# Routing in fewer steps, the last rows' statistics on ScalarE, and gathered rows waited for one by one

## What was changed

- The statistics of the last four row tiles: the addition of the residual also sums each row; ScalarE makes the mean and squares the row with a sum; GpSimd takes the variance from there. VectorE transposes tile 12's remainder ahead of the last normalisation.
- The chosen expert is marked in three steps (mask times 4, 3, 2, 1, maximum, comparison) in place of seven.
- The rank of a token takes one matmul in place of sixteen; the tiles before it are counted by four shifted additions on GpSimd.
- The weight is split into high and low part before it is placed, so GpSimd has two placing products in place of three, and they start one step earlier.
- Each gathered slot has its own semaphore, in place of one for a pair.
- GpSimd splits the third expert's first weights ahead of the last rows' deviations, in place of behind them. `UP_STEPS` holds the steps (1, 3), as before.

```diff
+        hot_order = keep.put("hot_order", [P, NE], F32)
+        weight_split = keep.put("weight_split", [P, 2, NT], F32R)
+        tile_counts = late.put("tile_counts", [P, 2, NT // 2 + NT, NE], F32)
...
-            for n in range(NT):
-                mm = pe.matmul(banks[0][:, 0:NT * NE], (ones_r if n else before_r)[:, :],
-                               hot_pad[:, NT - 1 - n:2 * NT - 1 - n, :].rearrange("p t e -> p (t e)"),
-                               start=(n == 0), stop=(n == NT - 1))
-            mm.then_inc(s_rank, 1)
-            pe.wait_ge(s_placed, 3)
+            pe.matmul(banks[0][:, 0:NT * NE], before_r[:, :], hot, start=True, stop=True).then_inc(s_rank, 1)
+            pe.wait_ge(s_placed, 2)
...
-                pe.wait_ge(s_rows[s // 2], 16 * len(PAIRS[s // 2]))
+                pe.wait_ge(s_rows[s], 16)
...
+            def row_squares(n):
+                act.wait_ge(s_side_dve, done("OP_rest", T0 + n))
+                act.activation(y_mean[:, n, 0:1], y_sum[:, n:n + 1], ACT.Copy, scale=-1.0 / D).then_inc(s_lmean, 1)
+                act.activation(y_mean[:, n, 1:2], y_sum[:, n:n + 1], ACT.Copy, scale=-D ** -1.5).then_inc(s_lmean, 1)
+                act.wait_ge(s_lmean, 2 * n + 2)
+                act.activation(res[:, 0, :], x1_row(T0 + n), ACT.Square, scale=D ** -0.5, bias=y_mean[:, n, 1:2],
+                               accum_out=y_mom[:, n, 2:3]).then_inc(s_lsq, 1)
...
-            for job in plan.tail[1 + QT:]:
+            act.wait_ge(s_x1[(T0 - NX) % NX], x1_count(T0 - NX))
+            for n in range(QT - 1):
+                row_squares(n)
+            take(("x1t", T0))
+            row_squares(QT - 1)
+            for job in plan.tail[2 + QT:]:
                 take(job)
...
-            for t in range(T0, NT):
+            take(("OP_rest", T0))
+            for t in range(T0 + 1, NT):
                 take(("OP_rest", t))
-                moments(t)
-                if t > T0:
-                    normalise(t - 1)
-            normalise(NT - 1)
+                last_normalise(t - 1)
+            take(("x1t", T0))
+            last_normalise(NT - 1)
...
-            step(dve.tensor_copy(hot_pad[:, NT - 1:, 0], route[:, EQ, :, 0]))
-            step(dve.tensor_scalar(taken, route[:, EQ, :, 0], -1.0, 1.0, ALU.mult, ALU.add))
-            for j in range(1, NE):
-                step(dve.tensor_tensor(hot_pad[:, NT - 1:, j], route[:, EQ, :, j], taken, ALU.mult))
-                if j < NE - 1:
-                    step(dve.tensor_tensor(taken, taken, hot_f[:, :, j], ALU.subtract))
+            step(dve.tensor_tensor(rt(POS), rt(EQ), hot_order[:, :].unsqueeze(1).to_broadcast([P, NT, NE]), ALU.mult))
+            step(dve.tensor_reduce(taken, rt(POS), AX_X, ALU.max))
+            step(dve.tensor_tensor(hot_pad[:, NT - 1:, :], rt(POS), taken.unsqueeze(2).to_broadcast([P, NT, NE]), ALU.is_equal))
...
+            step(dve.tensor_copy(weight_split[:, 0, :], weight))
+            step(dve.tensor_tensor(weight_split[:, 1, :], weight, weight_split[:, 0, :].bitcast(F32), ALU.subtract))
             dve.wait_ge(s_counts, 1)
+            step(dve.tensor_copy(tile_counts[:, 0, NT // 2:, :], banks[1][:, 0:NT * NE].rearrange("p (t e) -> p t e", e=NE)))
...
+            dve.wait_ge(s_before, 4)
+            step(dve.tensor_tensor(rt(POS), rt(POS), tile_counts[:, 0, NT // 2 - 1:NT // 2 + NT - 1, :], ALU.add))
...
+            split_up(0, NUPS)
             for t in range(T0, NT):
                 inverse_deviation(t)
-            for e in range(NUPS, NE):
+            for e in range(NUPS + 1, NE):
                 split_up(0, e)
...
+            for n in range(4):
+                a, b, back = n % 2, (n + 1) % 2, NT // 2 - 2 ** n
+                if n:
+                    pool.wait_ge(s_before, n)
+                    pool.wait_ge(s_route, R_COUNT + 1)
+                pool.tensor_tensor(tile_counts[:, b, NT // 2:, :], tile_counts[:, a, NT // 2:, :],
+                                   tile_counts[:, a, back:back + NT, :], ALU.add).then_inc(s_before, 1)
+            pool.wait_ge(s_route, R_PLACE)
+            for n in range(2):
+                pool.tensor_tensor(placed[:, :, 1 + n, :], inside[:, :, 0:SW],
+                                   weight_split[:, n, :].bitcast(F32).unsqueeze(2).to_broadcast([P, NT, SW]),
+                                   ALU.mult).then_inc(s_placed, 1)
...
-                    bounds_check=NT * P - 1, oob_is_err=False).then_inc(s_rows[s // 2], 16)
+                    bounds_check=NT * P - 1, oob_is_err=False).then_inc(s_rows[s], 16)
```

More of the change, by code:

```diff
@@ L57 @@
 VLAG, NP = 4, 3
+UP_STEPS = (1, 3)
 DOWN_WITH = {2: (0,), 3: (1,), 4: (2,), 5: (3,), 6: (4,), 7: (5,), 8: (6,), 9: (7,)}
@@ L66 @@
 EQ, DIFF, EXPD, MAX, POS, TILES, TMP, W, FULL, PAST = range(10)
-R_DIFF, R_HOT, R_LANE = 3, 10, 28
+R_DIFF, R_HOT, R_COUNT, R_PLACE, R_LANE = 3, 6, 11, 27, 28
 R_ROWS = R_LANE + QT + 1
@@ L398, in build @@
         s_var, s_rstd = semaphore("variance_guarded"), semaphore("rstd_done")
+        s_lmean, s_lsq = semaphore("last_rows_mean"), semaphore("last_rows_squares")
         s_route = semaphore("routing_step")
@@ L404, in build @@
         s_downraw = [semaphore(f"down_raw_loaded{n}") for n in range(NDS)]
-        s_rows = [semaphore(f"rows_gathered{n}") for n in range(NPAIR)]
+        s_zeros = semaphore("tile_counts_padded")
+        s_before = semaphore("earlier_tiles_counted")
+        s_rows = [semaphore(f"rows_gathered{n}") for n in range(NS)]
         s_uphi, s_uplo, s_uplo_dve = semaphore("up_hi"), semaphore("up_lo_by_pool"), semaphore("up_lo_by_dve")
@@ L557, in sync @@
                     store_x1(plan.normal_at[u])
-                if u < U and u // PER_GROUP == NG - 1 and u % PER_GROUP in (1, 3):
-                    load_up(0, u % PER_GROUP // 2 + NUPS)
+                if u < U and u // PER_GROUP == NG - 1 and u % PER_GROUP in UP_STEPS:
+                    load_up(0, UP_STEPS.index(u % PER_GROUP) + NUPS)
                 while stacks:
@@ L760, in tensor @@
             pe.wait_ge(s_counting, 1)
-            pe.matmul(banks[1][:, 0:NT * NE], ones_r[:, :], hot_pad[:, NT - 1:, :].rearrange("p t e -> p (t e)"),
-                      start=True, stop=True).then_inc(s_counts, 1)
-            for n in range(NT):
-                mm = pe.matmul(banks[0][:, 0:NT * NE], (ones_r if n else before_r)[:, :],
-                               hot_pad[:, NT - 1 - n:2 * NT - 1 - n, :].rearrange("p t e -> p (t e)"),
-                               start=(n == 0), stop=(n == NT - 1))
-            mm.then_inc(s_rank, 1)
-            pe.wait_ge(s_placed, 3)
+            hot = hot_pad[:, NT - 1:, :].rearrange("p t e -> p (t e)")
+            pe.matmul(banks[1][:, 0:NT * NE], ones_r[:, :], hot, start=True, stop=True).then_inc(s_counts, 1)
+            pe.matmul(banks[0][:, 0:NT * NE], before_r[:, :], hot, start=True, stop=True).then_inc(s_rank, 1)
+            pe.wait_ge(s_placed, 2)
             for t in range(NT):
@@ L981, in scalar @@
                     unit_exp(u)
-                    if u // PER_GROUP == NG - 1 and u % PER_GROUP in (1, 3):
-                        split_up(0, u % PER_GROUP // 2)
+                    if u // PER_GROUP == NG - 1 and u % PER_GROUP in UP_STEPS:
+                        split_up(0, UP_STEPS.index(u % PER_GROUP))
             head_copied(NB * NH - 1)
             head_values(NB * NH - 1)
-            for job in plan.after_loop + plan.tail[0:1 + QT]:
+            def row_squares(n):
[5 more added lines that the diff above has]
+                               accum_out=y_mom[:, n, 2:3]).then_inc(s_lsq, 1)
+            for job in plan.after_loop + plan.tail[0:1]:
                 take(job)
@@ L1128, in take @@
                         dve.wait_ge(s_side, done("x1t", t - NX))
-                    lo = dve.tensor_tensor(x1_row(t), bank[:, :], residual(t), ALU.add)
+                    if kind == "OP_rest":
+                        lo = dve.tensor_tensor_reduce(out=x1_row(t), in0=bank[:, :], in1=residual(t), scale=1.0, scalar=0.0,
+                                                      op0=ALU.add, op1=ALU.add, accum_out=y_sum[:, t - T0:t - T0 + 1])
+                    else:
+                        lo = dve.tensor_tensor(x1_row(t), bank[:, :], residual(t), ALU.add)
                 elif kind == "x1t":
@@ L1139, in moments @@
             def moments(t):
-                dve.wait_ge(s_side_dve, done("OP_rest" if t >= T0 else "OP", t))
+                dve.wait_ge(s_side_dve, done("OP", t))
                 dve.bn_stats(stats[:, t % 2, :], x1_row(t)).then_inc(s_st, 1)
@@ L1203, in vector, with last_normalise @@
                 take(job)
-            for t in range(T0, NT):
-                take(("OP_rest", t))
-                moments(t)
-                if t > T0:
-                    normalise(t - 1)
-            normalise(NT - 1)
-            for job in plan.tail[1 + QT:]:
+            def last_normalise(t):
+                dve.wait_ge(s_rstd, t + 1)
```

(40 more changed lines are left out.)

## The computation

```python
x = _layernorm(x + _L0_attn_ref(x, Wq, bq, Wk, bk, Wv, bv, Wo, bo))
logits = x @ Wr + br
probs = softmax(logits); top_w, top_idx = top_k(probs, 1)
g = einsum('td,edf->tef', x, Wg); u = einsum('td,edf->tef', x, Wu)
y = einsum('tef,efd->ted', silu(g) * u, Wd)
out = take_along_axis(y, top_idx) * top_w
x = _layernorm(x + out)
```

## Where the time went without the edit

| what | value |
|---|---|
| time, median of 3 (lowest, highest) | 1245.37 us (1242.51, 1249.0) |
| the profiled execution: its own time, its span | 1246.4 us, 1244.6 us |
| busy in the span: TensorE, VectorE, ScalarE, GpSimd | 93%, 62%, 46%, 25% |
| mean granted TensorE clock, share of full | 0.974 |
| TensorE matmul 128x512 (L588) before 470 us, behind 476 us | 0.40 us, 0.63 us |
| statistics of one last row tile, VectorE (L1141 and L1143) | 0.70 us and 0.18 us |
| square with sum of one row tile, ScalarE, at the end of the kernel (L1032) | 723 ns and 186 ns |
| lane tables of the listing, VectorE (L1261), four in line | 506.82 to 511.03 us |
| 24 expert products of the first pair, of the second | 3.89 us, 2.88 us |

### Its profile

One profiled execution on the slowest core, in us unless ns is written; L12 is line 12 of the kernel. 1 busy time (PEld: TensorE's weight loads), 2 busy tenths in 40 slices (PEclk: granted clock), 3 DMA queues, 4 the chain that ended last, 5 costly groups with the idle time before them and its releaser, 6 DMA issues.

```text
span 1244.6 us, 27816 instructions
## 1 busy us (share of the span) xinstructions
PE 1163.5 (93%) x8697; PEld 1060.8 (85%) x8697; DVE 768.8 (62%) x1978; ACT 567.9 (46%) x1395; POOL 307.7 (25%) x443
## 2 busy tenths in 40 slices
PE   6998999999999986499999999999999999999994
PEld 5887888888898875498899899889989988998993
DVE  3666778677767775456545664664566366546664
ACT  3676766676767672143232332333233233323354
POOL 5400211201020123433302320331133033113336
PEclk9999999999999997599999999999999999999997
DMA  8222224222322230352223132222312231331202
GB/s 274 65 51 66 68 73 117 53 54 77 94 63 75 67 105 34 109 154 60 77 69 103 48 90 68 69 69 84 88 52 85 69 85 53 88 83 52 86 36 101
DMA packets 109685, 100.11 MB, mean 80 GB/s; under 512 B 12847, under 2 KB 81839, under 8 KB 109552
## 3 DMA queue, kind: packets, MB, share of 16 engines
q1 hardware_dynamic: 104784, 87.85, 25.0%
q0 software_dynamic: 3040, 9.18, 2.2%
q10 hardware_dynamic: 1728, 1.31, 0.3%
HBM read 64.74 MB, written 9.18 MB: 59 GB/s over the span
## 4 chain that ended last, share of the span: by engine, by line
PE 75%; POOL 5%; DVE 5%; ACT 4%; DMA 4%; issue 4%; SPq 2%; ACTq 0%; DVEq 0%; POOLq 0%
PE bank L810 35%; PE bank L588 13%; PE bank L835 10%; PE bank L726 4%; PE bank L709 4%; POOL up_lo L1460 4%; PE bank L822 3%; PE bank L698 2%; SPq L480 2%; DMA up_raw<-in_Wu_dram 2%; DMA q_stack<-qk_lo 1%; ACT probs L918 1%; DVE probs L1158 1%; PE bank L735 1%; PE bank L686 1%
## 5 line engine op out<-in xcount | busy, mean ns | idle before, releaser
L810 PE MATMUL bank<-up_hi,xsT_hi 128*128 x1216 | 355.9, 293 | 6.9 <-POOL up_lo L1460 5.6
L810 PE MATMUL bank<-up_hi,xsT_lo 128*128 x1216 | 344.2, 283 | 0.0
L810 PE MATMUL bank<-up_lo,xsT_hi 128*128 x1216 | 344.2, 283 | 0.0
L1460 POOL TENSOR_TENSOR up_lo<-up_raw,up_hi 128x256 fp32r<-128x256 f32 x241 | 169.7, 741 | 479.4 <-ACT up_hi L950 479.2
L1299 DVE SCALAR_TENSOR_TENSOR h_tok<-bank,row_weight,silu 128x128 f32<-128x128 f32 x304 | 93.5, 347 | 292.5 <-ACT silu L1014 291.3
L810 PEld LDWEIGHTS bank<-up_hi,xsT_hi 128*128 128x128 f32 x1216 | 232.6, 191 | 13.5 <-issue 13.2
L810 PEld LDWEIGHTS bank<-up_hi,xsT_lo 128*128 128x128 f32 x1216 | 233.4, 192 | 0.3
L810 PEld LDWEIGHTS bank<-up_lo,xsT_hi 128*128 128x128 f32 x1216 | 232.8, 191 | 0.0
L1014 ACT ACTIVATE silu<-bank 128x256 f32<-128x256 f32 (+1 forms) x160 | 59.6, 373 | 364.1 <-PE bank L810 364.1
L1316 DVE TENSOR_TENSOR y<-bank,y 128x512 f32<-128x512 f32 x295 | 199.0, 689 | 0.4
L918 ACT ACTIVATE probs<-probs,neg_max 128x512 f32<-128x512 f32 (+3 forms) x256 | 136.5, 558 | 59.9 <-DVE neg_max L1158 58.9
(11 more groups left out here) (168 smaller groups left out, 2081.9 us busy)
## 6 DMA issues: line engine op xcount, KB each, us to landing
up_raw<-in_Wg_dram SPq DMA_DIRECT2D x64, 256.0 KB, 3.6
up_raw<-in_Wu_dram SPq DMA_DIRECT2D x64, 256.0 KB, 4.4
down_raw<-in_Wd_dram SPq DMA_DIRECT2D x64, 256.0 KB
k_stack<-qk_hi SPq DMA_DIRECT2D x128, 64.0 KB, 2.0
q_stack<-qk_hi SPq DMA_DIRECT2D x128, 64.0 KB, 2.0
k_stack<-qk_lo SPq DMA_DIRECT2D x64, 64.0 KB, 2.0
q_stack<-qk_lo SPq DMA_DIRECT2D x64, 64.0 KB, 2.0
x_tok<-in_x_dram SPq DMA_DIRECT2D x3, 1024.0 KB, 6.5
```

What stands on the lines that cost most here:

```text
L810: mm = pe.matmul(bank[:, n * 2 * P:(n + 1) * 2 * P], a[:, s, k, :], up_w[w][k][:, :, :].rearrange("p a f -> p (a f)")[:, bass.ds(at, 2 * P ...
L1460: pool.tensor_tensor(up_w[1][k][:, e, :], up_raw[:, idx % NUPS, k, :, :].rearrange("p g f -> p (g f)"), up_w[0][k][:, e, :].bitcast(F32), ...
```

## Forecast, written ahead of the run

The prediction took the stretch from attention's end to the first expert products as a chain of waits whose savings reach the end almost in full: 1.6 + 3.2 + 1.0 = 5.8 us, giving 1239.5 us, range 1235.5 to 1243.5.

## Timing with the edit

The kernel needs nearly the same time, 0.34% less.

The changed kernel takes 1239.87 us (median of 12 runs, 1236.72 to 1244.65) against 1244.8 us for the kernel before beside it (12 runs): a ratio of 0.9966, with a 95% interval from 0.9952 to 0.9979. By that ratio it is 4.2 us less, between 2.6 and 6.0 (the two medians are 4.9 us apart). The profiled execution's span is 1239.9 us, at a mean granted clock of 0.977.

What follows compares the result with a forecast made beforehand.

Steps and rivals of the forecast that it cites:

- What the stretch saves: End of attention to first expert products, about 50 us of steps in line: 5.8 us saved, almost in full at the end.
- Last rows: Statistics on ScalarE, about 1.4 us a row, and an earlier transposed row start the first router products 1.6 us earlier.
- Routing: Marking saves 0.8 us, the 1.77 us rank wait goes, about 1.0 returns, a GpSimd product goes: listing ends 3.2 us earlier.
- Gather: Waiting row by row leaves half of 1.97 us of transposes behind the last landing: 1.0 us gained.
- Nothing of it lost later: Expert loop starts earlier and runs as before, so none of the 5.8 us is lost.
- The strongest way to slower: Low clock through the first pass of ten pairs, about 1.0 us a pair, ending near 1249.5 us; slower given 0.04.

Runs made afterwards that it cites:

- second pair: Changed kernel and kernel before, both run again unaltered on one chip: 1240.71 us (ratio 0.9966) and 1244.15 us (ratio 0.9992).
- first pair: The first traces of the changed kernel and the kernel before; timed 1239.87 us against 1244.8 us, ratio 0.9966.
- a kernel with the long stream: Changed kernel with only the routing put back (seven marking steps, sixteen rank products, three placing products): 1245.3 us, ratio 0.9999.
- the first experiments: Changed kernel with last rows put back (1244.79 us), routing put back (1245.3), wait on pairs put back (1240.65), or a delay ahead of the routing (1248.02).

## Looking back

### Why the prediction was right, and which steps were not

The time was forecast at 1239.5 us and came at 1239.87, inside the range, and the outcome was the one given the best chance, within 0.5%. That the number came so close is luck. The forecast took 5.8 us off a start of 1245.37, the median of three runs; beside the changed kernel the kernel before took 1244.8, and the gain by the ratio is 4.2 us. The stretch between the end of attention and the first expert product saved more than forecast, and the expert loop took some of it back.

- **What the stretch saves.** Forecast 5.8 us; the traces show 6.3 us (51.2 to 44.9) and, in a second pair on one chip, 6.8 us (51.0 to 44.2). That the steps stand in one line and come off the end in full held within what the runs resolve: with 6.4 us of idle VectorE steps put in ahead of the routing, the kernel took 7.0 us more, about 2 us either way; its trace has 5.1 of them in the stretch and 1.9 in the loop's waits.
- **Last rows: right in kind, sized too low.** Forecast 1.6 us for moving their statistics to ScalarE, measured 2.5 to 2.6 between the pairs of traces, and 3.1, in part by the clock, with them put back alone. A row's statistics on ScalarE took 1.15 us (478.43 to 479.57) and not the 1.4 that was put for them, and the first router product came 2.0 us earlier. In the first trace the first eight router products also ran at the full granted clock, 0.24 us each instead of 0.35.
- **Routing: right, the main part.** Forecast 3.2 us, measured 3.5: from the last logit to the list of rows the changed kernel takes 13.50 us, and with the old routing put back alone 16.99 us again, as before. Marking the chosen expert in three steps gave 0.8 us, as said. From the first step behind the marking to VectorE's use of the ranks 2.96 us pass instead of 3.97, less 0.26 for the addition behind it: 0.75 us, where 1.77 less 1.0 was forecast. The rest is in the placing, where the third GpSimd product is gone and the two that are left took 2.17 us from start to end against 2.40 for the first two of before.
- **Gather: sized too high.** Waiting for each gathered row by itself, and not for a pair, was put at 1.0 us, half of the transposes. It measured 0.2 in the first pair of traces and 0.6 over all (11.1 with pairs, 10.5 row by row). The transposes behind the last landing are half, but the first expert product starts behind them after 0.9 us instead of 1.6, which is 0.7; and in the first pair the fourth row landed 4.67 us behind its issue instead of 4.14 (3.8 to 4.7 over all traces).
- **"Nothing of it lost later": the step that failed.** The expert loop does not run as before. TensorE stands idle 8.7 to 9.4 us at the 15 pass starts, against 6.4 to 6.9 before. Part of that comes of its instruction stream, which is shorter by fifteen products, so that the fetches of its instructions fall into other passes' weight loads: fifteen idle products, which restore the length and nothing else, put the fetches back where they were (in the sixth pass 6.45 us behind the last up product instead of 8.5) and the idle time to 7.6 us. The timed runs do not resolve that, and on another chip a kernel with the long stream idled 10.5 us. What makes the rest stays open; moving the tiles by 160 bytes does not (6.8 us in the kernel before with its tiles moved).
- **The strongest way to slower** was a clock that stays low through the first pass. It did not come: the 24 expert products of the first pair took 4.1 us, against 3.9 before, and those of the second 2.9.

The main cause of the measured 4.2 us: the stretch behind attention is shorter, by about 3.5 us in the routing, 2.5 in the last rows and 0.6 in the gather, less 2 to 3 us of waits for weights in the loop.

A 16 KB fetch of instructions held one DMA engine for 1.0 us, and the pass whose weight load it met started 1.0 us late, as the load's last packets came from one engine alone. The Trainium skill, page "DMA: Bandwidth & Descriptors", section "Queues, rings and completion order", says that each DMA engine takes turns between the queues it has work for, a packet at a time. That fits the trace, which lists the fetch as one packet; the taking of turns itself no run here shows.

### What to carry to other kernels

In a stretch where every step waits for the one before, sum the steps: the sum of 5.8 us came out within 1 us of the traces' 6.3 and 6.8. Then ask what else the edit alters: fewer instructions on TensorE moved its instruction fetches here, and a loop that waits on weight loads at every pass lost or won about 2 us by that. When a gain is partly missing in untouched code, run both kernels on one chip and compare the same waits there before blaming the change's own steps. And when each of two parts put back alone undoes the whole gain, look where the time went before adding them up.

### What was not expected of the hardware

A fetch of 16 KB of instructions shares the DMA engines with the kernel's own loads and held one of them for about 1.0 us; where one fell among the last weight loads of a pass, TensorE stood idle up to 2.2 us at its start, and 0.2 to 0.4 in most passes without one. With the same stream the places of these fetches repeated within 0.6 us in three traces on two or more chips, and stood elsewhere in the four traces of the first experiments, on another chip than the later ones.

The four lane tables of the listing on VectorE took 4.2 us with three GpSimd products beside them and 3.44 us with two that end earlier, with the same instructions; 4.20 us came back when the old routing with its three products was put back. The Trainium skill, page "GPSIMD Engine Reference", section "8. Key points", says that GpSimd shares its SBUF interfaces with VectorE and that they contend when VectorE's instruction has two inputs in SBUF. The traces agree with that, as the lane tables have two. It was not on the path here: the listing waited for GpSimd's products.
